# An attention and expert kernel: split parts written once, six loads a stack, and a new order of the extra work in each step

### What is the reference?

```python
h = _layernorm(x) * (1 + ca) + sa            # ca, sa, ... from silu(c) @ wmod
q, k, v = h @ Wq.T, h @ Wk.T * scale, h @ Wv.T
qk = where(causal, einsum('bthd,bshd->bhts', qh, kh), -inf)
qkv = einsum('bsdh,bhts->bthd', vh, softmax(qk))
x = x + ga * ((layernorm(qkv) * gamma + beta) @ Wo.T)
h = _layernorm(x) * (1 + cb) + sb
bids = sigmoid(h @ conf_w.T + conf_b) * wealth
combine = softmax weights of the top 2 bids of each token, by expert
x = x + gb * sum_e combine_e * ((silu(h @ gate_e.T) * (h @ up_e.T)) @ down_e.T)
```

### Which lines change?

The scratch tensors of parts in DRAM are laid out by head with each part once, so q and k of a batch are written by three transfers of 128 KB each (one part a transfer), where it was three of 384 KB each (all parts, once for each place). Each stack is loaded by six transfers of 24 partitions (three of q, three of k) where two of 72 were. At the start, ones and zeros of the stacks are written ahead of most loads of x, the loads of batches 4 to 7 go behind those of the first stacks, the 36 warm-up matmuls are gone, two of the spreads of the modulation are placed among the first `nat` units, and some statistics and memsets are moved. In the steps, each engine's loop over k with its conditions is written out for the four g, with the extras at other places among the units; here are TensorE's orders for g = 0 and part of g = 1, and part of VectorE's for g = 1; the rest is of the same kind.

```diff
 def adaln_attention_moe(nc, x, cT, wmod, wqT, wkT, wvT, woT, gamma, beta,
                         confT, conf_b, wealth, gateT, upT, downT, out):
-    qd = nc.dram_tensor("q_parts_dram", [B * E, PARTS, PARTS, S], BF16, kind="Internal").ap()
-    kd = nc.dram_tensor("k_parts_dram", [B * E, PARTS, PARTS, S], BF16, kind="Internal").ap()
+    qd = nc.dram_tensor("q_parts_dram", [B * H, PARTS, D, S], BF16, kind="Internal").ap()
+    kd = nc.dram_tensor("k_parts_dram", [B * H, D, PARTS, S], BF16, kind="Internal").ap()
...
-        WARM = 36
...
@@ -374,6 +373,11 @@
         def _(sp):
             def x_load(b):
                 sp.dma_start(xall[:, b], x[b].rearrange("(n p) e -> p n e", p=P)).then_inc(x_in[b], 16)
+
+            def max_zero(g):
+
+                sp.dma_start(qst[g][0:MPARTS].rearrange("p j (n t) -> p (j n) t", t=P),
+                             zero_b[0:MPARTS].unsqueeze(1).broadcast_to([MPARTS, J * TB, P])).then_inc(st_in[g], 16)
 
             sp.dma_start(cs[:], cT).then_inc(c_in, 16)
             x_load(0)
+            sp.wait_ge(zeroed, 5)
+            sp.wait_ge(ones_set, 1)
+            sp.dma_start(kst_all[0:MPARTS].rearrange("p g j (n t) -> p (g j n) t", t=P),
+                         ones_b[:].unsqueeze(1).broadcast_to([MPARTS, H * TB, P])).then_inc(ones_in, 16)
+            for g in range(G):
+                max_zero(g)
             x_load(1)
             sp.dma_start(conf_w[:], confT).then_inc(fc_in, 16)
             sp.dma_start(confb[:], conf_b).then_inc(fc_in, 16)
             sp.dma_start(wealth_bc[:], wealth.broadcast_to([P, NX])).then_inc(fc_in, 16)
-            for b in range(2, B):
+            for b in range(2, 4):
                 x_load(b)
 
-            def parts_out(b, parts, ready, dst):
-
-                hold("sp", sp, ready, b + 1)
-                for i in range(PARTS):
-                    sp.dma_start(dst(bass.ds(b * E, E), i), parts[:]).then_inc(qk_out, 16)
-
-            def q_out(b):
-                parts_out(b, qparts, q_parts, lambda rows, i: qd[rows, :, i, :])
-
-            def k_out(b):
-                parts_out(b, kparts, k_parts, lambda rows, i: kd[rows, i, :, :])
-
-            def max_zero(g):
-
-                sp.dma_start(qst[g][0:MPARTS].rearrange("p j (n t) -> p (j n) t", t=P),
-                             zero_b[0:MPARTS].unsqueeze(1).broadcast_to([MPARTS, J * TB, P])).then_inc(st_in[g], 16)
+            def q_out(b, i, ready):
+
+                sp.wait_ge(ready, b + 1)
+                sp.dma_start(qd[b * H:(b + 1) * H, i], qparts[:, i, :]).then_inc(qk_out, 16)
+
+            def k_out(b, i, ready):
+                sp.wait_ge(ready, b + 1)
+                sp.dma_start(kd[b * H:(b + 1) * H, :, i].rearrange("h d t -> (h d) t"), kparts[:, i, :]).then_inc(qk_out, 16)
 
             def stacks_in(b, g):
                 max_zero(g)
@@ -412,9 +414,12 @@
 
             def parts_in(b, g):
 
-                for dst, src in ((qst[g], qd), (kst[g], kd)):
-                    sp.dma_start(dst[MPARTS:KALL], src[bass.ds(b * E + g * J * D, J * D)]
-                                 .rearrange("(j d) a b t -> (d a b) j t", j=J)).then_inc(st_in[g], 16)
+                heads = slice(b * H + g * J, b * H + (g + 1) * J)
+                q_rows = qd[heads].rearrange("j a d t -> (a d) j t")
+                k_rows = kd[heads].rearrange("j d b t -> (d b) j t")
+                for i in range(PARTS):
+                    sp.dma_start(qst[g][MPARTS + i:KALL:PARTS], q_rows).then_inc(st_in[g], 16)
+                    sp.dma_start(kst[g][MPARTS + i * D * PARTS:MPARTS + (i + 1) * D * PARTS], k_rows).then_inc(st_in[g], 16)
 
             def max_rows(b, g):
 
@@ -432,8 +437,10 @@
                 if there(b, g, 1):
                     max_rows(*step_at(b, g, 1))
                 if g == 0 and has_batch(b + 1):
-                    q_out(b + 1)
-                    k_out(b + 1)
+                    for i in range(PARTS):
+                        q_out(b + 1, i, q_parts)
+                    for i in range(PARTS):
+                        k_out(b + 1, i, k_parts)
 
                 if isinstance(b, int) and 1 <= G * b + g <= 6:
                     for i in (2 * (G * b + g - 1), 2 * (G * b + g - 1) + 1):
...
 
-            sp.wait_ge(ones_set, 1)
-            sp.dma_start(kst_all[0:MPARTS].rearrange("p g j (n t) -> p (g j n) t", t=P),
-                         ones_b[:].unsqueeze(1).broadcast_to([MPARTS, H * TB, P])).then_inc(ones_in, 16)
-            sp.wait_ge(zeroed, 5)
-            for g in range(G):
-                max_zero(g)
-
-            def part_out(parts, ready, i, dst):
-
-                sp.wait_ge(ready, 1)
-                sp.dma_start(dst, parts[:, i, :].unsqueeze(1).broadcast_to([P, PARTS, S])).then_inc(qk_out, 16)
-
-            part_out(qparts, q_hi, 0, qd[0:E, 0, :, :])
-            part_out(qparts, q_mid, 1, qd[0:E, 1, :, :])
-            part_out(kparts, k_hi, 0, kd[0:E, :, 0, :])
-            part_out(qparts, q_parts, 2, qd[0:E, 2, :, :])
-            part_out(kparts, k_mid, 1, kd[0:E, :, 1, :])
-            part_out(kparts, k_parts, 2, kd[0:E, :, 2, :])
+            q_out(0, 0, q_hi)
+            q_out(0, 1, q_mid)
+            k_out(0, 0, k_hi)
+            q_out(0, 2, q_parts)
+            k_out(0, 1, k_mid)
+            k_out(0, 2, k_parts)
             hold("sp", sp, qk_out, 96)
             for g in range(G):
                 sp.wait_ge(qpat_set, g + 1)
                 sp.wait_ge(kpat_set, g + 1)
                 parts_in(0, g)
             max_rows(0, 0)
+            for b in range(4, B):
+                x_load(b)
             all_steps(step)
 
 
@@ -524,7 +521,7 @@
             def nat(b, g, k):
 
                 if k == 0:
-                    pe.wait_ge(st_in[g], 48 * (b + 1))
+                    pe.wait_ge(st_in[g], 16 * (1 + 2 * PARTS) * (b + 1))
                 ago = freed_by(k, NAT, NBANKS)
                 if not (isinstance(b, int) and NAT * (4 * b + g) + k < ago):
                     pe.wait_ge(nat_done, NAT * (4 * b + g) + k + 1 - ago)
@@ -666,51 +663,216 @@
                 pe.matmul(psM[:, 0:NX], ones[:], taken[:, TB], start=True, stop=True).then_inc(count_full, 1)
 
             def step(b, g):
-                for k in range(NAT):
-                    if there(b, g, 2):
-                        nat(*step_at(b, g, 2), k)
-                    if k < UNITS:
-                        scores(b, g, k)
-                    if k == 1 and g == 2 and has_batch(b - 2):
-                        rank(b - 2)
-                    if k == 2 and g == 2 and has_batch(b - 1):
-                        turn_attn(b - 1)
-                    if k == (3 if g == 2 else 2) and there(b, g, -2):
+                if g == 0:
+                    if there(b, g, 2):
+                        nat(*step_at(b, g, 2), 0)
+                    scores(b, g, 0)
+                    if there(b, g, 2):
+                        nat(*step_at(b, g, 2), 1)
+                    scores(b, g, 1)
+                    if there(b, g, -1):
+                        values(*step_at(b, g, -1), 1)
+                    if there(b, g, 2):
+                        nat(*step_at(b, g, 2), 2)
+                    scores(b, g, 2)
+                    if there(b, g, -2):
                         turn_values(*step_at(b, g, -2))
-                    if k == (5 if g == 2 else 4) and there(b, g, 1):
+                    if there(b, g, 2):
+                        nat(*step_at(b, g, 2), 3)
+                    scores(b, g, 3)
+                    if there(b, g, 2):
+                        nat(*step_at(b, g, 2), 4)
+                    if there(b, g, -1):
+                        values(*step_at(b, g, -1), 2)
+                    if there(b, g, 1):
                         turn_max(*step_at(b, g, 1))
-                    if k in (1, 3, 5) and there(b, g, -1):
-                        values(*step_at(b, g, -1), (k + 1) // 2)
-                    if k == 9:
-                        values(b, g, 0)
-                    if isinstance(b, int) and k == 9 and 4 * b + g in LATER:
+                    scores(b, g, 4)
+                    if there(b, g, 2):
...
+                elif g == 1:
+                    if there(b, g, 2):
+                        nat(*step_at(b, g, 2), 0)
+                    scores(b, g, 0)
+                    if there(b, g, 2):
+                        nat(*step_at(b, g, 2), 1)
+                    scores(b, g, 1)
+                    if there(b, g, 2):
+                        nat(*step_at(b, g, 2), 2)
+                    if there(b, g, -2):
+                        turn_values(*step_at(b, g, -2))
+                    if there(b, g, -1):
+                        values(*step_at(b, g, -1), 0)
+                    scores(b, g, 2)
+                    if there(b, g, 2):
+                        nat(*step_at(b, g, 2), 3)
+                    scores(b, g, 3)
+                    if there(b, g, -1):
+                        values(*step_at(b, g, -1), 1)
```

(250 more changed lines are left out.)

327 lines of the change are left out of this document (230 added, 97 removed).

### Where does the old version spend its time?

The page is one execution under the profiler, slowest core; times in us unless marked ns, Lnnn a source line. Parts: engine busy times, 40 slices in busy tenths (PEclk is TensorE's granted clock), DMA queues, the critical chain, the costliest instruction groups (busy, mean ns, idle before and its releaser), DMA issues.

```text
span 624.5 us, 16272 instructions
## 1 busy us (share of the span) xinstructions
PE 564.2 (90%) x5181; PEld 417.1 (67%) x5182; DVE 471.6 (76%) x1592; ACT 405.7 (65%) x716; POOL 244.0 (39%) x328
## 2 busy tenths in 40 slices
PE   7579999999999999999999987999989999999930
PEld 4245555555656566565565544999989999999930
DVE  6798677788879878987888774788776666666636
ACT  6316677686777867877876778677646555565512
POOL 7201302032452533633624336455755333233326
PEclk9557999999999999999999999999989999999985
DMA  6724577636253353353353202112332111111138
GB/s 181 238 67 153 157 201 252 200 79 209 67 186 102 84 179 88 105 193 83 107 190 67 53 6 58 32 36 61 100 100 59 52 52 43 47 51 48 39 131 289
DMA packets 66886, 69.38 MB, mean 111 GB/s; under 512 B 9620, under 2 KB 58260, under 8 KB 66820
## 3 DMA queue, kind: packets, MB, share of 16 engines
q1 hardware_dynamic: 61924, 57.46, 31.7%
q0 software_dynamic: 4320, 8.99, 4.6%
q10 hardware_dynamic: 576, 2.10, 0.9%
HBM read 36.92 MB, written 31.03 MB: 109 GB/s over the span
## 4 chain that ended last, share of the span: by engine, by line
PE 62%; DMA 11%; DVE 9%; ACT 5%; SPq 5%; issue 4%; POOL 3%; POOLq 0%; ACTq 0%; DVEq 0%
PE psN L789 20%; PE psO L800 10%; PE psO L567 9%; DMA k_parts_dram<-kparts 5%; PE psN L533 5%; PE psT L548 4%; DMA kst_all<-k_parts_dram 4%; DVE negm L1164 3%; PE psN L535 3%; ACT probs L917 3%; PE psT L550 2%; PE psM L575 2%; PE psM L593 1%; PE psT L779 1%; SPq L406 1%
## 5 line engine op out<-in xcount | busy, mean ns | idle before, releaser
L1164 DVE TENSOR_REDUCE negm<-psN 128x1 f32<-128x512 f32 (+3 forms) x352 | 214.2, 634 | 48.8 <-PE psN L535 47.3
L917 ACT ACTIVATE probs<-psT 128x512 f32<-128x512 f32 x320 | 184.7, 598 | 55.3 <-PE psT L550 54.1
L789 PE MATMUL psN<-probs 128*128 128x128 f32 x1136 | 141.1, 278 | 2.2 <-ACT probs L1039 2.1
L789 PEld LDWEIGHTS psN<-probs 128*128 128x128 f32 x1136 | 134.9, 195 | 2.6 <-issue 2.6
L1792 POOL DMA_INDIRECT expert_out<-kst_all,dest x71 | 69.0, 972 | 105.0 <-DVE kst_all L1560 103.3
L533 PE MATMUL psN<-kst_all,qst_all 74*128 74x256 bf16 (+2 forms) x384 | 102.9, 288 | 7.0 <-DMA kst_all<-k_parts_dram 6.6
L548 PE MATMUL psT<-qst_all,kst_all 74*128 74x256 bf16 (+2 forms) x384 | 99.9, 278 | 5.7 <-ACT probs L917 3.7
L567 PE MATMUL psO<-probs,vaug 128*32 128x512 f32 (+3 forms) x1024 | 95.1, 444 | 0.6
L535 PE MATMUL psN<-kst_all,qst_all 117*128 117x128 bf16 x512 | 93.5, 227 | 0.0
L1039 ACT ACTIVATE probs<-gu_w 128x1024 f32 x71 | 74.9, 1056 | 24.9 <-PE psN L789 23.7
L550 PE MATMUL psT<-qst_all,kst_all 117*128 117x128 bf16 x512 | 85.7, 221 | 0.0
(11 more groups left out here) (241 smaller groups left out, 730.4 us busy)
## 6 DMA issues: line engine op xcount, KB each, us to landing
q_parts_dram<-qparts SPq DMA_DIRECT2D x24, 384.0 KB, 3.6
k_parts_dram<-kparts SPq DMA_DIRECT2D x24, 384.0 KB, 3.9
qst_all<-q_parts_dram SPq DMA_DIRECT2D x32, 288.0 KB
kst_all<-k_parts_dram SPq DMA_DIRECT2D x32, 288.0 KB
kst_all<-dispatched SPq DMA_DIRECT2D x71, 66.0 KB
xall<-in_x SPq DMA_DIRECT2D x8, 256.0 KB, 4.2
gu_w<-in_gateT SPq DMA_DIRECT2D x4, 512.0 KB, 5.0
gu_w<-in_upT SPq DMA_DIRECT2D x4, 512.0 KB, 5.6
```

Source lines behind the costliest of these rows:

```text
L789: mm = pe.matmul(bank[par][:, c * P:(c + 1) * P], ew[par][:, half, c * P:(c + 1) * P], xgT[par], start=True, stop=True)
L917: nc.scalar.activation(probs[:, g % 2, 512 * u:512 * (u + 1)], psT[:, u % TBANKS, :], ACT.Exp, scale=SOFTMAX_SCALE).then_inc(exp_done, 1)
L1164: nc.vector.tensor_reduce(dst, src, axis=AX.X, op=ALU.max, negate=True).then_inc(nat_done, 1)
```

### How fast was the old version?

| | before |
|---|---|
| median of 3 runs | 629.11 us (624.56 to 629.9) |
| the profiled execution's own time, and its span in the trace | 626.27 us, 624.5 us |
| busy TensorE matmul, VectorE, ScalarE, GpSimd | 564.2, 471.6, 405.7, 244.0 us |
| granted TensorE clock in 0-20, 20-40, 40-60, 60-80 us | 0.91, 0.50, 0.65, 1.00 |
| TensorE busy in 250-300 us, VectorE, ScalarE | 47.4, 42.7, 38.8 of 50 us |
| moved by DMA | 69.38 MB in 66886 packets |
| write of parts | 48 of 384 KB, landing after 3.6 to 3.9 us (medians) |
| load of stacks | 64 of 288 KB |

### What was expected?

Bound: a ring of engines waiting for each other and one transfer chain a batch. Transfers about 5 us, start 2 us and order 6 us sum to -13 us, from 629.1 to 616 us, between 603 and 630.

### Faster or slower?

The kernel now needs 2.6% less time.

| | before | after |
|---|---|---|
| median of 10 runs each | 625.92 us | 610.83 us (606.85 to 616.75) |
| ratio to the kernel before, with its 95% interval | | 0.9738 [0.9698, 0.9777] |
| profiled execution's own time, span | 626.27, 624.5 us | 614.18, 612.4 us |
| first to last exponential of the attention (start) | 47.1 to 381.0 us | 45.9 to 366.8 us |
| from there to the end of the span | 243.5 us | 245.6 us |

The change is 2.6% faster by this ratio and 2.4% by the two medians. All ratios here are of fast runs alone, without the odd one over 1.5% above the fastest of its kernel, and differ by up to 0.25% from the quotients of the medians. The two traces lie 12.1 us apart: the attention steps are 13.0 us shorter (333.9 us became 320.9 us), the start 1.2 us, and the part behind them is 2.1 us longer.

What follows compares the result with a forecast made beforehand.

Steps and rivals of the forecast that it cites:

- shorter transfers: Attention steps: two thirds of the written bytes go, chain 1 to 3 us shorter a batch, about 5 of 6.6 us back.
- the order of the extras: Attention steps: the new order closes some waits for scores, 0.2 us a step over 30 steps, -6 us.
- the start: Before the attention steps: the 4.52 us write shortens and is reached earlier, less the lost warm-up; net -2 us.
- a ring of waits: 32 attention steps, 10.9 us each: no engine is really full; engines waiting for each other set the period.
- The chain of write and load: Once a batch, on the path: split parts are written (5.55 us), only then the stacks are loaded (4.28 us).
- four more issues: Queue, each stack: four added load issues at 0.34 us or a little more, about 1.6 us, ahead of the maxima's rows.
- the loss of the warm-up matmuls: At the start: without the warm-up matmuls the first projections run slower by about 2 us.
- The rival: Steps: 128 extra issues delay rows of maxima 0.6 us a step, order gives nothing: about 640 us; slower by over 1%: 0.14.

### Why was the prediction right on the whole, and where its terms were wrong?

The time fell from 625.92 us to 610.83 us, by 15.1 us, where 13 us were forecast, from three terms: 5 us from shorter transfers, 6 us from the order of the extras (the other work placed among the attention units), 2 us at the start.

The main cause is the new order of the extra work among the units, and the shorter write of the parts is the second. The period of a batch of four steps fell from 42.95 us to 39.81 us. With the new transfers alone in the old kernel it fell by 0.5 us (to 42.47 us), with the new order and start but the old transfers by 1.7 us (to 41.29 us), with both by 3.0 us (39.98 us), all three with the 36 warm-up matmuls at the start. The start does not recur in a period, so the 1.7 us are the order's. Kernels that differ only in the warm-up have periods 0.1 to 0.4 us apart, so the 0.5 us are hardly clear of the scatter. In times: the transfers alone 622.99 us against 629.0 us, order and start alone 616.92 us against 628.58 us, both 606.05 us against 629.0 us.

- **Right: no engine set the pace by its own work; a ring of waits did.** TensorE looked busy for 47.4 of 50 us in a stretch of the attention and did 488 matmuls in it; after the change it is busy for 49.9 us and does 525. The same work, placed otherwise, takes less time. The gain is larger than its idle time, because weight loads that waited for VectorE to free a bank of scores (45.5 us in the attention before, 24.2 us after) lay in part inside spans that count as busy: over four batches the busy time fell from 165.1 to 158.9 us for 1673 and 1680 matmuls, and the idle time from 6.7 to 0.4 us. The order does this: with it alone those waits are 25.3 us, with the new transfers alone 42.8 us. Weight loads wait longer for the exponentials in exchange, 17.8 us where it was 12.4.
- **Mis-sized: the order.** Forecast were 0.2 us a step, 6 us. Measured were 1.7 us a batch of four steps, 0.4 us a step, with the old transfers, and 2.5 us a batch (42.47 to 39.98 us), 0.6 us a step, with the new ones; in times 11.7 us and 16.9 us together with the start, whose gain was little or none. I had taken only a part of VectorE's visible idle time as recoverable; before the maxima it fell from 43.4 to 31.3 us.
- **Right in size, wrong in path: the transfers.** The chain of write and load was on the path, as I had said: DMA made up 11% of the chain that ended last, and 4% after. Forecast were 5 us, as TensorE's idle time on the load; alone the new transfers gave 6.0 us. But that idle time fell only from 6.6 us to 4.6 us over the span, and where the other 4 us came from is shown in part only (the first exponential started 2.0 us earlier). I had priced four more issues at 1.6 us. They mostly take 3.1 us (4.0 us for six against 0.85 us for two), which eats what the shorter write gives on the queue: the wait for a write fell from 3.5 us to 1.2 us, and from the first write of k to the first row of maxima it is 7.8 to 8.6 us instead of 6.8 to 8.2 us. With the loads cut in three on the old threefold writes, the kernel took 652.73 us, 23.7 us more. So more, smaller loads are a cost by themselves, and here the shorter write makes them pay; a shorter write with two loads was not run.
- **The two parts probably help each other, at the edge of what the times show.** The ratios of each alone, 0.9892 and 0.9839, multiply to 0.9733; both together, with the warm-up, gave 0.9625. The three intervals combine to about 0.0095 on a difference of 0.0108; by quotients of the medians the difference is 0.0086. The periods point the same way: 0.5 and 1.7 us alone, 3.0 us together, 0.8 us more than the sum where the scatter is up to 0.4 us. The waits fit it: with the new transfers alone TensorE still waits 3.5 us for `lnT` (ScalarE's copy of the normalised attention output) and 3.1 us for the exponentials, and with the new order alone 5.1 us for loads and 1.5 us for rows of maxima.
- **Wrong: the start and the warm-up.** I priced the loss of the warm-up matmuls at 2 us of slower first projections, inside a net gain of 2 us at the start. The first exponential comes 1.2 us earlier, so the net was near, but its parts were not. The new transfers alone bring it from 47.1 to 45.1 us; the new start and order, with the old transfers and the warm-up, make it 48.1 us; and in three pairs of kernels that differ only in the warm-up it is 0.3 to 0.8 us later without it, not 2. These are single executions. In time, putting the 36 matmuls back into the changed kernel brought 610.83 us to 606.05 us (ratios 0.9738 and 0.9625), with 0.3 us of it at the start (45.6 against 45.9 us), and taking them out of the kernel before cost nothing (ratio 0.9998). In the profiled executions most of the loss lies behind the steady steps: from 336 to 344 us the changed kernel's granted clock is 0.50, 1.2 GHz, after 8 us in which TensorE was busy for only 6.4; with the warm-up it was busy for 7.3 us there and the clock stayed at 1.00.
- **That the total came out near is partly luck, because two errors cancel**: order and start together gave 11.7 to 16.9 us where their two terms were 8, and 5 us by the medians, 7 by the ratios, were lost again without the warm-up.
- **The rival** (more issues hold back the rows of maxima, 640 us) did not come true here: TensorE's wait for those rows rose from 0.4 to 1.9 us only, though the chain that ended last goes through them three times between 40 and 400 us (8.9 us) and did so once before (4.4 us). Its price is real in a kernel with six loads but the old writes, at 652.73 us. There TensorE's idle time is on the load itself (19.3 us) and hardly on the rows (0.2 us), but the chain that ended last goes through the rows in three of seven batches.

What stays open: why the changed kernel is slower without the warm-up, with dips of the clock so much later. It shifts the start of the steps by some tenths of a us, and in the kernel before it makes no difference, so where the dips fall may be a matter of alignment. The run-to-run times of the changed kernel fit that (606.85 us at a mean granted clock of 0.951, 614.18 us at 0.932), but the clock is not all of it: at a mean of 0.945 the changed kernel took 608.22 us and the one with the warm-up 603.98 us. The changed kernel with and without the warm-up was compared with the kernel before, each beside its own runs of it (625.92 and 629.0 us), and not side by side. The start was not separated from the order by a run, and which of the moved extras brings the gain was not tried. Nor is it shown why the part behind the last exponential is longer with the new order, 244.6 to 246.6 us in the four kernels that have it and 242.0 to 243.7 us in the four with the old.

The Trainium skill, "TensorE: Matmul & The Clock Gate", Part 1, puts the price of the ramp of the clock at under 1% of a typical kernel's span. The pair of the kernel before is in line with it: the same time with and without the warm-up (ratio 0.9998). The loss in the changed kernel, 0.8% by the medians and 1.2% by the ratios, is no test of it, as it is not a ramp at the start: in the profiled executions most of it lies behind 290 us.

### What carries over to other kernels?

When several engines wait for each other in a ring, a busy share of 95% of the one in the middle can hide more waiting than its idle time shows: look at the weight loads' waits, and count instructions in a stretch of whole periods before and after. Price a split transfer by its issues on its queue, for its own shape, and set that against the bytes saved; here six loads without the shorter writes cost 3.8%. When a change bundles a small removal (a warm-up) with the rest, test the bundle with that piece put back.

### What of the hardware was not expected

Issuing a load of a stack on the queue mostly took 0.41 to 0.44 us for 72 neighbouring partitions, 0.53 us for 24 neighbouring ones, and 0.76 to 0.85 us for 24 partitions with a step of three: a third of the data, and up to twice the issue (single issues took 1 us and more). The loads also differ in how they read DRAM, so whether the step of the partitions is the cause is not shown. A write of one third of the bytes (128 KB for 384 KB) landed after 1.8 us instead of 3.9 us in the median for k, and 2.4 us instead of 3.6 us for q.
